# Full-bank score matmuls for the row maxima, an earlier token load, moved scans, and dense layers split by bank

## The edit

Four things change. The `max` matmuls always write a full bank of 512 keys (the window is moved left at the end of the sequence), and `top` still reduces the same 384 or fewer columns of them. The token, text and position loads go to parts of `ring` instead of `xs`, and wait for the last sum of the last Mamba layer instead of its output projection. Scans 38 to 42 of the first layer stand by themselves between the stack loads and the temporal maxima, scans 44 to 47 of the second layer between the stack loads and the cross maxima, and the `load` step stands first behind the sums. The dense steps `cen`, `conv`, `z`, `dbc` and `dt` become three steps each, one PSUM bank per step, with new weights in the weaving; waits come at the first and the signal at the last.

```diff
+WIDE = 512
...
+CHUNKED = ("cen", "conv", "z", "dbc", "dt")
...
-    return order + [("affine", L), ("sum",)]
+    steps = []
+    for s in order + [("affine", L), ("sum",)]:
+        steps += [("chunk", s, c) for c in range(CH)] if s[0] in CHUNKED else [s]
+    return steps
...
+    if what == "chunk":
+        return 1.3 if step[1][0] == "conv" else 0.7
...
-    order = woven(first, rest[SPLIT:place("scan", 0, 40)]) + t_tops
-    order += woven(t_exps, rest[place("scan", 0, 40):place("sums", 0)])
+    order = woven(first, rest[SPLIT:place("scan", 0, 38)]) + rest[place("scan", 0, 38):place("scan", 0, 43)] + t_tops
+    order += woven(t_exps, rest[place("scan", 0, 43):place("sums", 0)])
     order += woven(s_tops, rest[place("sums", 0):second])
     order += woven(s_exps, rest[second:place("scan", 1, 27)])
-    order += woven(turn, rest[place("scan", 1, 27):place("sums", 1)])
-    order += woven(c_tops, rest[place("sums", 1):] + head[:ENTRY])
+    order += woven(turn, rest[place("scan", 1, 27):place("scan", 1, 44)]) + rest[place("scan", 1, 44):place("sums", 1)]
+    after = place("sums", 1) + 1
+    order += woven(c_tops, rest[after - 1:after] + head[:1] + rest[after:] + head[1:ENTRY])
...
-        tokens = xs[0:FEAT, 0, 0:IMG]
-        texts = xs[:, 0, IMG:T]
-        pe_cols = xs[:, 1, 0:IMG]
...
+        tokens, texts, pe_cols = m_t1[0:FEAT, 0:IMG], m_t1[:, IMG:T], bc_rest[:, 0:IMG]
...
-                        sp.wait_ge(S["m_full"], at(em, "m_full", SLOT[("cen", L)] + 1 - PER["m_full"]))
+                        sp.wait_ge(S["y_sum"], at(em, "y_sum", 0))
...
-                def dense(pairs, rows=P):
-                    for c in range(CH):
-                        for i, (lhsT, rhs) in enumerate(pairs):
-                            x = mm(PS[0:rows, c, 0:C3], lhsT, rhs[:, c * C3:(c + 1) * C3], start=(i == 0), stop=(i == len(pairs) - 1))
+                def dense(pairs, c, rows=P):
+                    for i, (lhsT, rhs) in enumerate(pairs):
+                        x = mm(PS[0:rows, c, 0:C3], lhsT, rhs[:, c * C3:(c + 1) * C3], start=(i == 0), stop=(i == len(pairs) - 1))
...
+                    c = None
+                    if step[0] == "chunk":
+                        step, c = step[1:]
...
-                        pe.wait_ge(S["m_read"], at(em, "m_read", SLOT[step]))
-                        dense([(wi_z[:, l, u * P:(u + 1) * P], h_pad[:, 3:3 + T])]).then_inc(S["m_full"], 1)
+                        if c == 0:
+                            pe.wait_ge(S["m_read"], at(em, "m_read", SLOT[step]))
+                        x = dense([(wi_z[:, l, u * P:(u + 1) * P], h_pad[:, 3:3 + T])], c)
+                        if c == CH - 1:
+                            x.then_inc(S["m_full"], 1)
...
+                        k0 = min(c * C3, T - WIDE)
+                        off = c * C3 - k0
                         for j in range(2):
-                            dst = PS[:, base + j, 0:cols]
-                            x = mm(dst, q_stack[:, r, 2 * p + j, qb * P:(qb + 1) * P], k_stack[:, r, 2 * p + j, c * C3:c * C3 + cols],
+                            dst = PS[:, base + j, 0:WIDE]
+                            x = mm(dst, q_stack[:, r, 2 * p + j, qb * P:(qb + 1) * P], k_stack[:, r, 2 * p + j, k0:k0 + WIDE],
                                    start=True, stop=not diag)
                             if diag:
-                                x = mm(dst[:, cols - P:cols], ident, mask_q, start=False, stop=True)
+                                x = mm(dst[:, off + cols - P:off + cols], ident, mask_q, start=False, stop=True)
...
-                        b0 = bank(("max", q, i))
-                        reduce(max3[:, qb, 2 * p:2 * p + 2, c], PS[:, b0:b0 + 2, 0:cols], AX.X, ALU.max).then_inc(S[READ[("max", q, i)]], 1)
+                        b0, off = bank(("max", q, i)), max(0, c * C3 - (T - WIDE))
+                        reduce(max3[:, qb, 2 * p:2 * p + 2, c], PS[:, b0:b0 + 2, off:off + cols], AX.X, ALU.max).then_inc(S[READ[("max", q, i)]], 1)
```

More of the change, by code:

```diff
@@ L196 @@
 for _s in M_ORDER:
-    if _s[0] in SLOT_STEPS:
+    _s = _s[1] if _s[0] == "chunk" else _s
+    if _s[0] in SLOT_STEPS and _s not in SLOT:
         SLOT[_s] = len(SLOT)
@@ L614, in program @@
                         if i == 0:
-                            pe.wait_ge(S["m_read"], taken(em, ("emb",)))
+                            if c == 0:
+                                pe.wait_ge(S["m_read"], taken(em, ("emb",)))
                             terms = [(centre, h0)]
                         else:
-                            pe.wait_ge(S["gated"], at(em, "gated", CH * i))
+                            if c == 0:
+                                pe.wait_ge(S["gated"], at(em, "gated", CH * i))
                             terms = [(wo_c[:, 2 * (i - 1) + u, :], xs[:, u, :]) for u in range(U)] + [(centre, h_pad[:, 3:3 + T])]
-                        dense(terms).then_inc(S["m_full"], 1)
+                        x = dense(terms, c)
+                        if c == CH - 1:
+                            x.then_inc(S["m_full"], 1)
                     elif what == "var":
@@ L635, in program @@
                         l, u = step[1:]
-                        if u == 0:
-                            if l == 0:
+                        if c == 0:
+                            if u == 0 and l == 0:
                                 pe.wait_ge(S["m_read"], taken(em, ("spread", 0)))
-                            else:
+                            elif u == 0:
                                 pe.wait_ge(S["affined"], at(em, "affined", l))
-                        pe.wait_ge(S["m_read"], at(em, "m_read", SLOT[step]))
@@ L642, in program @@
-                        dense([(conv_wi[:, l, j, u * P:(u + 1) * P], h_pad[:, j:j + T]) for j in range(TAPS)]).then_inc(S["m_full"], 1)
+                            pe.wait_ge(S["m_read"], at(em, "m_read", SLOT[step]))
+                        x = dense([(conv_wi[:, l, j, u * P:(u + 1) * P], h_pad[:, j:j + T]) for j in range(TAPS)], c)
+                        if c == CH - 1:
+                            x.then_inc(S["m_full"], 1)
                     elif what == "z":
                         l, u = step[1:]
-                        pe.wait_ge(S["m_read"], at(em, "m_read", SLOT[step]))
@@ L646, in program @@
-                        dense([(wi_z[:, l, u * P:(u + 1) * P], h_pad[:, 3:3 + T])]).then_inc(S["m_full"], 1)
+                        if c == 0:
+                            pe.wait_ge(S["m_read"], at(em, "m_read", SLOT[step]))
+                        x = dense([(wi_z[:, l, u * P:(u + 1) * P], h_pad[:, 3:3 + T])], c)
+                        if c == CH - 1:
+                            x.then_inc(S["m_full"], 1)
                     elif what == "dbc":
                         l = step[1]
-                        pe.wait_ge(S["m_read"], taken(em, ("conv", l, 1)))
@@ L650, in program @@
-                        dense([(wx[:, l, u, :], xs[:, u, :]) for u in range(U)], SR).then_inc(S["m_full"], 1)
+                        if c == 0:
+                            pe.wait_ge(S["m_read"], taken(em, ("conv", l, 1)))
+                        x = dense([(wx[:, l, u, :], xs[:, u, :]) for u in range(U)], c, SR)
+                        if c == CH - 1:
+                            x.then_inc(S["m_full"], 1)
                     elif what == "dt":
                         l, u = step[1:]
-                        if u == 0:
-                            pe.wait_ge(S["dt_rows"], at(em, "dt_rows", l + 1))
@@ L655, in program @@
-                        pe.wait_ge(S["m_read"], at(em, "m_read", SLOT[step]))
-                        dense([(wdt[96:96 + RANK, l, u * P:(u + 1) * P], bc_rest[96:96 + RANK, :])]).then_inc(S["m_full"], 1)
+                        if c == 0:
+                            if u == 0:
+                                pe.wait_ge(S["dt_rows"], at(em, "dt_rows", l + 1))
+                            pe.wait_ge(S["m_read"], at(em, "m_read", SLOT[step]))
+                        x = dense([(wdt[96:96 + RANK, l, u * P:(u + 1) * P], bc_rest[96:96 + RANK, :])], c)
```

## The computation

```python
h = embed(x) + pe;  h = concat([h, txt])            # (16, 1152, 128)
for l in range(2):                                  # on layernorm(h)
    xs = silu(conv4(h @ Wi_x) + cb); z = h @ Wi_z   # 256 channels
    dt, B, C = split(xs @ Wx); delta = softplus(dt @ Wdt + bdt)
    s[t] = exp(delta[t]*A) * s[t-1] + delta[t]*xs[t]*B[t]   # 16 states
    y = sum_n(s*C) + xs*Dsk
    h = layernorm(y * silu(z) @ Wo + h)
...
q_t, k_t, v_t = ...                                 # per expert, chosen by a router
att = softmax(where(causal, q @ k.T * 16**-0.5, -inf)) @ v   # temporal
att = softmax(q @ k.T * 16**-0.5) @ v                        # spatial, then cross
out = x + cross + mlp(layernorm(x + cross))
```

## Where the time went without the edit

| what | value |
|---|---|
| median of 3 runs | 17041.14 us (17023.37 to 17046.93) |
| profiled execution | 17053.0 us, span 17051.1 us |
| TensorE matmul busy | 13069.6 us, 77% |
| VectorE busy | 10741.9 us, 63% |
| ScalarE busy | 7113.1 us, 42% |
| GpSimd busy | 3094.8 us, 18% |
| granted TensorE clock, mean | 0.827 of full speed |
| `top` reductions, L1183 | 4608, 4021.9 us, mean 920 ns |
| `max` matmuls, L750 | 9216, 2985.7 us, mean 425 ns |
| VectorE idle just before L1183, behind L750 | 1637.3 us |
| TensorE idle just before L750, behind L1183 | 1529.0 us |

### Profiler output for the unedited kernel

One profiled execution on the slowest core, in us unless ns is written; L12 is line 12 of the kernel. 1 busy time (PEld: TensorE's weight loads), 2 busy tenths in 40 slices (PEclk: granted clock), 3 DMA queues, 4 the chain that ended last, 5 costly groups with the idle time before them and its releaser, 6 DMA issues. The chain is left out here.

```text
span 17051.1 us, 198320 instructions
## 1 busy us (share of the span) xinstructions
PE 13069.6 (77%) x62344; PEld 5860.1 (34%) x62344; DVE 10741.9 (63%) x12274; ACT 7113.1 (42%) x10099; POOL 3094.8 (18%) x2596
## 2 busy tenths in 40 slices
PE   5577777877778777787777877777787777877878
PEld 2233333333333333333333333333333433333232
DVE  6766575665766667565665756657566576666743
ACT  2334444443444434444345443444444344443434
POOL 2312121111211112221122211212111121111200
PEclk8778888888888888888788887888888888887878
DMA  1111211112111121111112111121111211112110
GB/s 39 47 39 38 56 39 43 34 32 54 39 46 34 32 50 39 51 38 38 38 39 54 40 33 39 38 56 39 45 32 32 54 39 46 35 31 49 37 39 16
DMA packets 378568, 690.30 MB, mean 40 GB/s; under 512 B 51888, under 2 KB 250544, under 8 KB 373760
## 3 DMA queue, kind: packets, MB, share of 16 engines
q1 hardware_dynamic: 377440, 676.42, 16.7%
HBM read 567.09 MB, written 106.46 MB: 40 GB/s over the span
## 5 line engine op out<-in xcount | busy, mean ns | idle before, releaser
L1183 DVE TENSOR_REDUCE max<-PS 128x2 f32<-128x768 f32 (+2 forms) x4608 | 4021.9, 920 | 1991.9 <-PE PS L750 1637.3
L750 PE MATMUL PS<-k_stack,big 128*128 128x384 bf16 (+2 forms) x9216 | 2985.7, 425 | 1903.4 <-DVE max L1183 1529.0
L962 ACT ACTIVATE big<-PS 128x768 f32<-128x768 f32 (+2 forms) x4608 | 3397.7, 784 | 1564.6 <-PE PS L776 1194.9
L1251 POOL TENSOR_TENSOR ring<-ring 128x768 f32<-128x768 f32 x1536 | 2804.3, 1826 | 3308.0 <-DVE ring L1105 3140.2
L596 PE MATMUL PS<-ring,W 128*128 128x384 f32 x6144 | 2501.4, 530 | 87.9 <-POOL ring L1251 59.8
L1105 DVE TENSOR_TENSOR_SCAN ring<-ring,last 128x384 f32<-128x384 f32 x2048 | 2298.1, 1162 | 306.5 <-ACT ring L855 176.3
L776 PE MATMUL PS<-big,k_stack 128*128 128x384 bf16 (+2 forms) x9216 | 2162.8, 332 | 220.7 <-ACT big L962 107.9
L855 ACT ACTIVATE ring<-delta,a_neg 128x384 f32<-128x384 f32 x3072 | 1712.7, 608 | 1313.6 <-DVE ring L1105 1069.6
L1094 DVE TENSOR_TENSOR ring<-dx,PS 128x768 f32<-128x768 f32 x1536 | 1439.1, 937 | 1154.5 <-PE PS L672 1153.9
L750 PEld LDWEIGHTS PS<-k_stack,big 128*128 128x128 bf16 x9216 | 719.4, 109 | 4048.4 <-DVE max L1183 3369.5
L794 PE MATMUL PS<-big,v_aug 128*32 128x384 f32 (+2 forms) x18432 | 1948.1, 497 | 17.7 <-ACT big L962 17.7
(11 more groups left out here) (174 smaller groups left out, 10931.8 us busy)
## 6 DMA issues: line engine op xcount, KB each, us to landing
ring<-c_dram SPq DMA_DIRECT2D x1536, 192.0 KB, 3.0
parts_dram<-parts SPq DMA_DIRECT2D x288, 288.0 KB, 2.9
k_stack<-parts_dram SPq DMA_DIRECT2D x576, 144.0 KB, 5.1
big<-parts_dram SPq DMA_DIRECT2D x576, 144.0 KB
big<-params SPq DMA_DIRECT2D x16, 3084.0 KB, 10.8
h_dram<-ring SPq DMA_DIRECT2D x16, 576.0 KB, 2.8
hA<-h_dram SPq DMA_DIRECT2D x16, 576.0 KB, 3.8
big<-zero_dram SPq DMA_DIRECT2D x32, 288.0 KB
```

What stands on the lines that cost most here:

```text
L750: x = mm(dst, q_stack[:, r, 2 * p + j, qb * P:(qb + 1) * P], k_stack[:, r, 2 * p + j, c * C3:c * C3 + cols], start=True, stop=not diag)
L962: A(wts[:, n % 4, :, s:C3], PS[:, bank(step):bank(step) + 2, s:C3], ACT.Exp, scale=HD ** -0.5).then_inc(S[READ[step]], 1)
L1183: reduce(max3[:, qb, 2 * p:2 * p + 2, c], PS[:, b0:b0 + 2, 0:cols], AX.X, ALU.max).then_inc(S[READ[("max", q, i)]], 1)
L1251: add(state[:, r % RING, :, :], state[:, r % RING, :, :], c, ALU.mult).then_inc(S["out_ready"], 1)
```

## A guess before measuring

No one engine bounds the kernel; the bound changes by stage, and the diff acts where TensorE and VectorE take turns. About 35 us for each of some 14 overlapped elements, 490 us, gives 16550 us, range 16280 to 16880.

## On the chip

Faster: a run takes 1.2% less time than it did.

The kernel after takes 16828.11 us (16826.67 to 16842.03, 3 runs) against 17041.14 us. The ratio is 0.988, 95% interval [0.9857, 0.9902]: 213 us off where 491 were forecast. That lies inside the forecast range (16280 to 16880 us), near its slow end, with less than half of the forecast gain. The mean granted clock of TensorE rose from 0.827 to 0.884, while its matmul busy time fell only from 13069.6 to 12972.4 us.

What follows compares the result with a forecast made beforehand.

Steps and rivals of the forecast that it cites:

- Wide scores: Score matmuls of all maxima: a higher clock gains up to 12 us, extra columns cost about 5; 5 us net an element.
- up to 12 us to the temporal maxima: Temporal maxima: if the fuller TensorE is granted the higher clock, this stage gains up to 12 us, the others a few.
- charged extra columns to the spatial and cross maxima: In TensorE's stretches, the extra score columns cost about 5 us.
- The way feared: Maxima: clock stays 1.2 GHz, 288 units take 1.1 us, 46 us against 35; about 17200 us; chance of slower 0.09.
- Dense layers one bank at a time: Spatial and cross maxima: one bank at a time shortens VectorE's gaps; 8 to 12 us an element for both stretches.
- Token load behind the last sums: Token loads before the embedding: issued earlier, they land in time and end an 8.55 us TensorE wait; about 8 us.
- Scans behind the stack loads: Waits for the stacks before temporal and cross maxima: moved scans run in them; 10 us and 4 us an element.
- the 10 us for the scans before the temporal maxima: Before the temporal maxima: five scans run in the 15.9 us wait for the stacks; counted as 10 us.
- The 4 us for the same move before the cross maxima: Before the cross maxima: scans moved into the wait for the stacks gain 4 us.

## Afterwards

### Why the prediction was right in its direction and wrong in its size

The main cause of the measured gain is the granted clock of TensorE in the maxima. With the score matmuls alone widened to 512 columns the old kernel took 16827.8 instead of 17059.9 us, as much as the whole change, and the mean clock rose from 0.827 to 0.89.

The main cause that the gain was 213 us and not 491 is the dense layers, cut by bank with new weights. The change with the dense layers left whole takes 16685.9 us; cutting them gives 142 us of that back, 10.5 us an element, where a gain of 8 to 12 us was forecast.

The prediction added up four parts to about 35 us a batch element; its terms make 35 to 39. Point by point, per element (measured in the traces as the mean time of 14 elements in the main loop, 1041.2 us before and 1028.4 us after, and of its stretches between the first and the last reduction of an attention's maxima):

- Wide scores, forecast at 5 us net, measured 12.8 us alone. The mechanism was named, the term was mis-sized. The prediction gave up to 12 us to the temporal maxima, which run alone, and charged extra columns to the spatial and cross maxima, which are mixed with Mamba's dense layers. The temporal maxima gained 3.9 us, but the spatial and cross maxima gained 3.2 and 4.8 us too: there the higher clock also nearly halves Mamba's dense matmuls, four of which took 2.76 us at 1.2 GHz and 1.45 us at 2.4 GHz. The way feared, that the clock stays low and a unit (one pair of score matmuls) takes 1.1 us, is half seen: a unit does take 1.05 us at the lower clock, but that clock is granted less often (temporal stretch 0.61 before, 0.97 with wide scores alone, means of 14). What the engine did before: in one old temporal stretch TensorE was busy 55.24 of 69.9 us and stayed near 1.2 GHz, at 0.53. The Trainium skill, "TensorE: Matmul & The Clock Gate", section "What's actually happening", says that "the default state is throttled, and activity releases the throttle"; the trace agrees as far as it goes: with wider matmuls and nothing else changed, the same stretch was granted 0.94.
- Dense layers one bank at a time, forecast at 8 to 12 us gain, measured 2.9 us loss alone and 10.5 us loss beside the other parts. This step failed, and it is the largest miss. The prediction looked at the gaps that a whole layer leaves on VectorE. It put nothing for the new weights by which the program merges the steps of attention and of Mamba into one order (3.9 for a convolution and 2.1 for the others, instead of 1.9 for each layer). With the split alone and the old weight of 1.9 a layer, the kernel took 16907.5 us against 17047.0, a gain of 9.5 us an element, and VectorE's waits for TensorE in the spatial and cross maxima fell by 12.3 us, so the forecast mechanism holds; with the weights of the change it took 17120.5 us against 17059.9. The weights gave back the gain and more: the spatial maxima took 184.5 us with them and 173.8 us without. In one turn of these maxima TensorE waited 42.7 us for VectorE and 4.3 us for ScalarE's copy of the row maxima with the new weights, 34.6 and 0.6 us with the old.
- Token load behind the last sums, forecast at 8 us, measured 6.5 us alone (7.1 in the cross maxima), and the embedding matmul no longer waits. Right.
- Scans behind the stack loads, forecast at 14 us, measured 4.1 us alone. The step that failed is the 10 us for the scans before the temporal maxima, as if the wait could be filled for nothing: the time before these maxima grew by 4.4 us, and 3.3 us came back in the exponentials. The scans' own loads of C were issued behind the stacks on the same queue, GpSimd waited 15.04 us for them in the kernel after, and the first maxima, next in TensorE's order, stood behind the scans. The Trainium skill, "DMA: Bandwidth & Descriptors", section "Queues, rings and completion order", says that on each DMA engine descriptors are consumed in ring order; the trace agrees with C landing 11.3 us after issue, against a median of 3.0 us over the program. The 4 us for the same move before the cross maxima came near, with 3.1 us: there TensorE's wait for GpSimd fell from 4.6 to 1.1 us in one turn. The spatial maxima, whose order is unchanged, gained 2.5 us; why is open.

The three parts without the dense layers gave 23.3 us an element together where 27 were forecast. That is luck: one term was far too small and another far too large.

The four parts alone add up to 20.5 us an element and together give 12.8. Of the lost 7.7 us, 4.3 are in the spatial maxima, where the dense part costs 7.9 us alone and 10.9 us beside the others. That it costs more there is shown; why is open. The split with old weights beside the other three parts was not tried.

### What to carry to other kernels

Where TensorE feeds a slower engine in short bursts, look at the granted clock of that stretch first: a low clock taxes everything else in the stretch, and columns that nobody reads were worth their time here. When a step is split for an instruction order that is made by weights, keep each step's total weight first, and change the weights in a run of their own. Before work is moved into a wait for a load, ask which loads that work needs itself and where they stand in the queue.

### What the runs showed of the hardware that was not expected

More columns in the score matmuls, 512 instead of at most 384, made TensorE's total busy time smaller: 12901.8 us with this part alone against 13069.6 us, with the mean granted clock at 0.89 instead of 0.827. And a stretch in which TensorE was busy for 55.24 of 69.9 us (79%), with no idle time longer than 1.1 us, was granted a mean clock of only 0.53; with the wider matmuls it was busy for 49.47 of 65.3 us (76%) and was granted 0.94. The busy share in the profile did not show the clock.
